# Routing of six half batches moved into the attention of a transformer layer, the gated product on VectorE in two pieces

### What is the reference?

```python
sa, ca, ga, sb, cb, gb = mod[:, 0..5]          # from silu(c) @ wmod
ga, gb = sign(g) * max(abs(g), 0.25)
h = layernorm(x) * (1 + ca) + sa
x = x + ga * attention(h) @ wo.T               # causal, softmax in float32
h = layernorm(x) * (1 + cb) + sb
xn = rms_norm(h, scale)
scores_topk, idx = top_k(xn @ w_router.T, 2)
weights = softmax(scores_topk)
down = (u * silu(gate)) @ w_down[idx].T         # u, gate = xn @ w_up[idx].T
x = x + gb * (sum(down * weights) + h)
```

### What was edited?

The separate stage `route` goes, and its work joins the attention stage. Six half batches are routed inside the groups: each engine's list of steps gets the routing steps of half h from step 24 (2h + 3) + 14 on, at fixed distances; TensorE's routing products pass through the same ring of three PSUM banks as the score products. Two half batches and the table of tiles come behind the last group. The outputs of the last batch stay in SBUF, and the reciprocals of the sums come back from DRAM broadcast over the partitions, where before a TensorE product spread them. ScalarE applies the layer norm and the final row scaling, where VectorE did; the norm's scale is multiplied into the router and up weights. The product of modulated input and gate row, made by GpSimd in one operation before, is made by VectorE in two pieces (`take_product`). The up weights are loaded and mostly split within the last groups, and all buffers are laid out anew. The core of the diff:

```diff
+HALVES, INSIDE = 2 * B, 2 * B - 2
+
+
+def first_step(h):
+
+    return STEPS * (2 * h + 3) + 14
+
+
+def halves_at(i, c, last=INSIDE):
+
+    return [(h, STEPS * i + c - first_step(h)) for h in range(last) if 0 <= STEPS * i + c - first_step(h) < 3 * STEPS + 2]
+
+
+OP_AT, XT_AT, SC_AT, RK_AT = (16, 18), (32, 34), 38, 42
+AFTER = [("op", 6, 0), ("op", 6, 1), ("op", 7, 0), ("op", 7, 1), ("xt", 6, 0), ("xt", 6, 1), ("sc", 6), ("rk", 6),
+         ("xt", 7, 0), ("xt", 7, 1), ("sc", 7), ("rk", 7)]
+
+
+def route_entries(i, c):
+
+    order = []
+    for h, rel in halves_at(i, c):
+        order += [("op", h, n) for n in range(2) if rel == OP_AT[n]] + [("xt", h, n) for n in range(2) if rel == XT_AT[n]]
+        order += [("sc", h)] if rel == SC_AT else []
+        order += [("rk", h)] if rel == RK_AT else []
+    return order
+
+
 def ring_places():
 
     order = []
@@ -107,7 +135,8 @@
             first = LEAD + 2 * (STEPS * i + c)
             order += [first, first + 1] if first < UNITS_IN_ALL else []
             order += [("turn", i + 1)] if c == TURN and i + 1 < GROUPS else []
-    return {entry: e for e, entry in enumerate(order)}
+            order += route_entries(i, c)
+    return {entry: e for e, entry in enumerate(order + AFTER)}
...
+            def begin_half(h):
+
+                b, u = divmod(h, 2)
+                if h:
+                    store_base(h - 1)
+                if u == 0:
+                    load_rows(b)
+                sp.wait_ge(o_stored[u], FREE + 16 * OUTS * G * (b + 1))
+                load_sums(h, h, H)
+                if h < INSIDE:
+                    sp.dma_start(ot_in[:], dram["o"][b, :, :, u * BLK:(u + 1) * BLK].rearrange("(c h) d s -> (h d) c s", c=KC)).then_inc(rt["ot_in"], 16)
+                load_x(h)
...
+                h = (i - 3) // 2 if i % 2 and i >= 3 else None
+                if i == GROUPS - 1:
+                    sp.wait_ge(o_stored[1], FREE + 16 * OUTS * i)
+                    load_sums(INSIDE + 1, INSIDE, 12)
+                    sp.wait_ge(rt["ms_ready"], 2 * INSIDE)
+                    return_recips(INSIDE + 1, INSIDE, 12)
+                    load_x(INSIDE + 1)
                 store_out(g, b, 0)
+                if i % G == 1:
+                    load_gate_row(i // G)
+                if h is not None:
+                    begin_half(h)
                 if nxt:
                     store_maxima((g + 1) % G, i + 1)
+                if h is not None:
+                    return_recips(h, h + (h == INSIDE), H)
+                if i == GROUPS - 1:
+                    load_up(6)
                 store_out(g, b, 1)
                 if b < B - 1:
                     sp.wait_ge(pv_done[1], FREE + NU // 2 * (i + 1))
                     load_stacks(g, b + 1)
-
+                if i == GROUPS - G:
+                    sp.wait_ge(vs_ready, NG + GROUPS)
+                    for e in range(E // 2):
+                        load_up(e)
+                    sp.wait_ge(pv_done[1], FREE + NU // 2 * (i + 1))
+                    load_up(7)
...
+                if isinstance(entry, int):
+                    ins = scores(entry, MX + v)
+                elif entry[0] == "turn":
+                    ins = maxima_rows(entry[1], MX + v)
+                elif entry[0] == "op":
+                    ins = project_out(entry[1], entry[2], MX + v)
+                elif entry[0] == "xt":
+                    ins = transpose_half(entry[1], entry[2], MX + v)
+                elif entry[0] == "sc":
+                    ins = route_scores(entry[1], MX + v)
+                else:
+                    ins = ranks(entry[1], MX + v)
                 ins.then_inc(s_done[v], 1)
+
+            def project_out(h, part, bank):
+
+                if part == 0:
+                    pe.wait_ge(rt["ot_ready"], 2 * (h + 1))
+                    pe.wait_ge(rt["wog_ready"], h // 2 + 1)
+                for n in range(2):
+                    at = (2 * part + n) * P
+                    for kc in range(KC):
+                        ins = nc.tensor.matmul(ps[:, bank, n * D:(n + 1) * D], ot(h)[:, kc, at:at + P], wog[:, kc], start=kc == 0, stop=kc == KC - 1)
+                return ins
...
+            def route_at(i, c):
+
+                for h, rel in halves_at(i, c):
+                    if rel == 25 or rel == 26:
+                        take_z(h, rel - 25)
+                    if rel == XT_AT[0] or rel == XT_AT[1]:
+                        take_transposed(h, rel // XT_AT[1])
+                    if rel == 33 or rel == 35:
+                        take_squares(h, rel // 35)
+                    if rel == 44 or rel == 45:
+                        take_xn(h, rel - 44)
+                    if rel == 46:
+                        take_ratio(h)
+                    if rel == 47:
+                        copy_xn(h)
+                m = (STEPS * i + c - STEPS * (GROUPS - 2) - 14) // 2
+                if c % 2 == 0 and 0 <= m < 2 * KC:
+                    up_high(m)
+                m = (STEPS * i + c - STEPS * (GROUPS - 1) - 5) // 2
+                if c % 2 and 0 <= m < 2 * KC:
+                    if m == 0:
+                        act.wait_ge(pv_done[1], FREE + NU // 2 * (GROUPS - 1))
+                    up_high(2 * KC + m)
...
+            def route_at(i, c):
+
+                for h, rel in halves_at(i, c):
+                    if 66 <= rel < 66 + 2 * NB:
+                        scatter(h, rel - 66)
+                for h, rel in halves_at(i, c):
+                    if rel == 22:
+                        take_rstd(h)
+                    if rel == 42:
+                        take_rrms(h)
+                if i % G == G - 1 and c == 10:
+                    weigh_out(i // G)
...
+            def modulate(h, part, term):
+
+                half = z(h)[:, 2 * part:2 * part + 2]
+                row = rows3[:, (CB - SB, 0)[term]].unsqueeze(1).broadcast_to([P, 2, D])
+                if term == 0:
+                    dve.wait_ge(rt["z_ready"], 2 * h + part + 1)
+                    if part == 0:
+                        dve.wait_ge(rt["rows_in"], 16 * (h // 2 + 1))
+                    nc.vector.tensor_tensor(half, half, row, ALU.mult).then_inc(rt["h2_half"], 1)
+                else:
+                    dve.wait_ge(rt["h2_half"], 2 * h + part + 1)
+                    nc.vector.tensor_tensor(half, half, row, ALU.add).then_inc(rt["h2_ready"], 1)
...
+            def take_product(h, part):
+
+                dve.wait_ge(rt["h2_ready"], 2 * h + part + 1)
+                if 0 < h <= INSIDE and part == 0:
+                    dve.wait_ge(rt["base_stored"], 16 * h)
+                half = slice(2 * part, 2 * part + 2)
+                nc.vector.tensor_tensor(base(h)[:, half], z(h)[:, half], rows3[:, GB - SB].unsqueeze(1).broadcast_to([P, 2, D]),
+                                        ALU.mult).then_inc(rt["product_ready"], 1)
+
+            def add_base(h, part):
+
+                dve.wait_ge(rt["product_ready"], 2 * h + part + 1)
+                half = slice(2 * part, 2 * part + 2)
+                nc.vector.tensor_tensor(base(h)[:, half], base(h)[:, half], x1(h)[:, half], ALU.add).then_inc(rt["base_ready"], 1)
...
+            def route_at(i, c):
+
+                for h, rel in halves_at(i, c, INSIDE + 1):
+                    if rel == 3:
+                        take_recips(h, h + (h == INSIDE), H)
+                    if h == INSIDE:
+                        continue
+                    if rel == 14 or rel == 15:
+                        divide(h, rel - 14)
+                    if rel == OP_AT[0] or rel == OP_AT[1]:
+                        add_x(h, rel // OP_AT[1])
+                    if rel == 19 or rel == 20:
+                        take_stats(h, rel - 19)
+                    if rel == 21:
+                        aggregate(h)
+                    if rel == 24:
+                        minus_mean(h)
+                    if rel == 28 or rel == 30:
+                        modulate(h, (rel - 28) // 2, 0)
+                    if rel == 29 or rel == 31:
+                        modulate(h, (rel - 29) // 2, 1)
+                    if rel == SC_AT:
+                        find_best(h)
+                    if rel == 40:
+                        choose(h)
+                    if rel == RK_AT:
+                        take_slots(h)
+                    if rel == 41 or rel == 44:
+                        take_product(h, rel // 44)
+                    if rel == 43:
+                        positions(h)
+                    if rel == 45:
+                        scale_gap(h)
+                    if rel == 46 or rel == 47:
+                        add_base(h, rel - 46)
+                    if rel == 48:
+                        columns(h)
+                if i == GROUPS - 1 and c == 7:
+                    take_recips(INSIDE + 1, INSIDE, 12)
+                m = (STEPS * i + c - STEPS * (GROUPS - 2) - 19) // 2
+                if c % 2 and 0 <= m < 2 * KC:
+                    up_low(m)
```

(187 more changed lines are left out.)

679 lines of the change are left out of this document (289 added, 390 removed).

### What did one profiled run look like?

One profiled execution on the slowest core, in us unless ns is written; L12 is line 12 of the kernel. 1 busy time (PEld: TensorE's weight loads), 2 busy tenths in 40 slices (PEclk: granted clock), 3 DMA queues, 4 the chain that ended last, 5 costly groups with the idle time before them and its releaser, 6 DMA issues. The chain is left out here.

```text
span 1179.2 us, 20621 instructions
## 1 busy us (share of the span) xinstructions
PE 1024.2 (87%) x6026; PEld 603.6 (51%) x6027; DVE 794.7 (67%) x2467; ACT 541.9 (46%) x866; POOL 455.3 (39%) x579
## 2 busy tenths in 40 slices
PE   4898999999999999999937887524999999999995
PEld 2454433333333333333214665413888888888884
DVE  3657688888888888888215888876555555555553
ACT  1553466666666666666821122153333333333331
POOL 1333322222222222222231677760555555555554
PEclk9999999999999999999976666555999999999998
DMA  4496284444444444440035666530444444444443
GB/s 151 141 224 148 95 126 65 65 64 65 65 65 65 66 68 65 73 57 11 16 96 194 234 233 224 190 126 19 76 81 81 81 81 82 79 83 81 78 82 50
DMA packets 84566, 116.21 MB, mean 99 GB/s; under 512 B 13609, under 2 KB 60846, under 8 KB 83346
## 3 DMA queue, kind: packets, MB, share of 16 engines
q1 hardware_dynamic: 67794, 88.30, 32.6%
q0 software_dynamic: 16704, 27.08, 12.7%
HBM read 74.40 MB, written 40.60 MB: 98 GB/s over the span
## 5 line engine op out<-in xcount | busy, mean ns | idle before, releaser
L566 ACT ACTIVATE att_prob<-att_ps 128x384 f32<-128x384 f32 (+2 forms) x384 | 298.8, 812 | 135.9 <-PE att_ps L492 131.6
L423 PE MATMUL att_ps<-att_ks,att_qs 96*128 96x512 bf16 (+3 forms) x768 | 242.9, 331 | 16.5 <-DVE att_negmax L697 12.8
L695 DVE CUSTOM_DVE_ANT_0 att_masked<-att_ps,mask 128x128 bf16<-128x128 f32 (+3 forms) x512 | 234.8, 484 | 21.7 <-PE att_ps L423 20.7
L492 PE MATMUL att_ps<-att_qs,att_ks 98*128 98x512 bf16 (+3 forms) x768 | 234.0, 328 | 1.7 <-ACT att_prob L566 1.3
L652 POOL TENSOR_SCALAR_AFFINE_SELECT att_prob<-att_prob 128x256 f32<-128x256 f32 x256 | 104.1, 407 | 338.3 <-ACT att_prob L566 336.6
L697 DVE TENSOR_REDUCE att_negmax<-att_ps 128x1 f32<-128x512 f32 x256 | 176.1, 688 | 41.8 <-PE att_ps L423 40.4
L423 PEld LDWEIGHTS att_ps<-att_ks,att_qs 96*128 96x128 bf16 x768 | 74.5, 97 | 225.2 <-issue 65.1
L469 PE MATMUL att_ps<-att_prob,att_vs 128*32 128x512 f32 (+3 forms) x1536 | 163.4, 497 | 1.9 <-POOL att_prob L652 0.8
L1428 POOL DMA_INDIRECT exp_gb<-batch_gates,exp_batch x71 | 69.6, 981 | 167.8 <-DVE exp_y L1445 89.5
L1419 POOL DMA_INDIRECT out<-exp_y,exp_token x71 | 112.9, 1590 | 29.0 <-issue 21.2
L1339 PE MATMUL exp_ps<-wuh,exp_xth 128*128 x284 | 120.1, 423 | 1.1 <-DVE exp_xtl L1450 1.1
(11 more groups left out here) (166 smaller groups left out, 1537.6 us busy)
## 6 DMA issues: line engine op xcount, KB each, us to landing
att_qs<-q_parts SPq DMA_DIRECT2D x96, 128.0 KB, 4.6
att_ks<-k_parts SPq DMA_DIRECT2D x96, 128.0 KB, 7.1
exp_x<-x_by_expert SPq DMA_DIRECT2D x71, 129.0 KB, 2.1
wu<-in_wu SPq DMA_DIRECT2D x8, 1024.0 KB, 7.4
q_parts<-prj_parts SPq DMA_DIRECT2D x16, 384.0 KB, 2.5
k_parts<-prj_parts SPq DMA_DIRECT2D x16, 384.0 KB, 2.6
prj_x<-in_x SPq DMA_DIRECT2D x8, 512.0 KB, 5.1
o_heads<-att_out_sb SPq DMA_DIRECT2D x128, 32.0 KB
```

Of the source, the lines that this page charges most:

```text
L423: return nc.tensor.matmul(ps[:, bank, 0:n], qs[g][0:PRODUCTS * DH, head, qt * P:(qt + 1) * P], ks[g][0:PRODUCTS * DH, head, k0:k0 + n], st ...
L492: ins = nc.tensor.matmul(ps[:, bank, at:at + width], ks[g][0:ROWS, head, kt * P:(kt + 1) * P], qs[g][0:ROWS, head, q0:q0 + width], start=T ...
L566: nc.scalar.activation(prob[s % 2][:, head, 0:n], ps[:, ST + 2 * (c % 2):ST + 2 * (c % 2) + 2, :].rearrange("p a n -> p (a n)")[:, 0:n], A ...
L695: return nc.vector.tensor_tensor_reduce(masked[v][:, 0:n], ps[:, bank, 0:n], keep["mask"][:, BLK - n:], -1.0, -MASKED, ALU.add, ALU.min, out)
```

### How fast was the old version?

| what | before |
|---|---|
| median of 3 runs | 1180.23 us (1179.56 to 1181.6) |
| profiled execution: time, span | 1180.96 us, 1179.2 us |
| TensorE busy | 1024.2 us (87%) |
| VectorE busy | 794.7 us (67%) |
| ScalarE busy | 541.9 us (46%) |
| GpSimd busy | 455.3 us (39%) |
| mean granted TensorE clock | 0.915 |

### Did it help?

The edit saved 1.2% of the run time.

The kernel takes 1166.55 us (median of 4 runs, 1162.95 to 1168.21) against 1179.96 us before (4 runs too): ratio 0.9883, 95% interval 0.9859 to 0.9908. It is 13.4 us faster, clear of the noise, where 63 us were forecast. That is 1.2%, under the 2% from which a kernel counts as faster here, so the outcome is "the same", and the time lies outside the range given.

The account below looks back on a forecast made before the run. The prediction took VectorE, wanting 61 us per 53 us stretch, as the attention's busier engine. It summed 1180 us + 68 us of attention growth - 133 us of routing chain = 1115 us, stated as 1117 us, range 1092 to 1148 us.

Parts of the forecast that it names:

- the direction: Whole kernel: faster, 1117 us against 1180 us; chances faster 0.91, same 0.02, slower 0.07.
- The part behind the attention: After the attention: two half batches and the table of tiles take 75 us in place of 208 us, removing 133 us.
- The attention's growth: Attention: 10 us longer per half batch, less for the sixth, 58 us, plus 10 us of waits at shared PSUM banks.
- the pace: Attention, two groups of heads: VectorE wants 61 us and TensorE 59 us in each stretch of 53 us.
- The added work: Attention, each half batch routed inside: about 15.5 us more on VectorE and about 7 us more on TensorE.
- The last group: End of the attention: the sixth half batch adds less than 10 us, as it runs where the maxima are over.
- The rival named in the prediction: Attention stalls about 24 us a half batch, last two halves take 110 us: 1226 us; slower was given 0.07.

### Why the prediction had the direction right and the size wrong

The main cause of the outcome: routing taken into the attention saves 136.9 us behind it (206.1 us became 69.2 us) but makes the attention 95.3 us longer (447.9 to 543.2 us), and a new wait before the attention takes 26.0 us of what is left. With the two small loads issued first and nothing else changed, the kernel took 1142.2 us and not 1166.6 us. That wait alone is 24 us of the 49.5 us by which the forecast of 1117 us missed; without it the time is inside the forecast's range of 1092 to 1148 us. The rest is the attention, which grew by 27 us more than the 68 us forecast, less 4 us that the part behind it saved beyond the forecast.

The part behind the attention, right. The forecast put two half batches and the table at 75 us in place of 208 us, because the 47 us of loads at the opening of the old stage and most of the 21 us at its end would go. Measured were 69.2 us. The 75 us were estimated as a whole, so only the total can be checked.

The start, missed altogether. The forecast summed busy time and had no term for what must be there before the attention's first step. The change makes both VectorE and TensorE wait, ahead of their loops, for router weights scaled on VectorE, and issues the two loads for it behind 24 loads of 128 KB. The trace after shows them issued at 159 us and landed 15 us later; issued ahead of the stacks the scale landed in 1.8 us and the wait shrank from 25.5 to 1.2 us. The Trainium skill says in "DMA: Bandwidth & Descriptors", section "Queues, rings and completion order", that each DMA engine consumes one queue's descriptors in ring order; the two landing times, 14.8 and 1.8 us for the same 1 KB, agree with it. The diff held this: the loads' place in SyncE's list and the new wait in TensorE's were both to be read there.

The attention's growth, right in kind and too small in size. The forecast was 10 us a half batch, 58 us for the six, and 10 us of waits; it turned out 95.3 us: 71.2 us for five half batches, 4.0 us for one group in which VectorE waited for the first half batch's sums, 19.8 us for the last two groups, in which the sixth is finished, and 0.3 us at the start. The step that failed is the pace: the forecast took the busier engine, VectorE, and let the attention grow by little more than what its added work exceeded its idle time (61 us of work in a stretch of 53 us). No such idle time was used up.

- The added work was sized about right: 12.7 us on VectorE for each half batch, where 15.5 us were forecast, and 8.6 us on TensorE, where 7 us were. But the pair of groups, which is the time between two half batches, grew from 57.0 to 70.5 us, by 13.5 us: more than either engine's share and less than the sum, 21.3 us. VectorE's idle time in a pair was 8.3 us and became 9.1 us, TensorE's was 1.3 us and became 6.2 us. The forecast also took the pair for 53 us, which alone changes its excess of work by about 1 us.
- Two added loads show that neither engine had room, both set against the kernel with the two small loads first. About 16 us of extra statistics on VectorE (2.7 us a half batch) cost 14.4 us, and repeated transposes on TensorE, about 9 us (1.5 us a half batch), cost 10.7 us, each known to some 4 us. The two engines do their routing at different steps of a list that a ring of three banks holds together; that this is why VectorE's idle time could not be used fits these runs, but none isolates it. VectorE's waits for the routing's own inputs are not the main reason: with these inputs taken up one to three steps later some 29 us of such waits vanished from the trace, but the attention became only 4.1 us shorter (546.7 to 542.6 us), all of it in one group in which the first half batch's sums had come late. The whole kernel gained 8.3 us.
- The last group was booked as cheap because the maxima are over. It grew by 12.8 us (28.3 to 41.1 us), with ScalarE busy 35.2 us of it, where it was 22.1 us. With the eight splits of the weights taken out of the last two groups of the kernel with the small loads first, its last group took 37.7 us in place of 44.0 us, and the part behind grew by 7.3 us, so the placing was about neutral.

The product of modulated input and gate row, in two pieces on VectorE, is not what held the gain back. Given to GpSimd again in one operation, the kernel took 1145.8 us against 1142.2 us, with overlapping intervals. VectorE was rid of 6.8 us over five half batches, but a pair of small operations of its own that read two tiles of SBUF grew from 1.4 to 7.5 us over them, each time ending just behind GpSimd's work. Three groups with the product took 34.6 to 38.8 us; in the two others GpSimd has one more operation behind the product, the pair took 2.4 to 2.5 us, TensorE waited 2.3 to 2.4 us behind it, and the group took 40 us at a granted clock of 0.87. In these two the clock also fell once before the product began (0.50 in the windows 381.63 to 384.51 and 525.13 to 527.99 us), and the cause of that stays open.

The rival named in the prediction, that every inserted step stalls the attention for its whole latency (24 us a half batch) and the last two half batches take 110 us, did not come true: a pair of groups grew by 13.5 us, and the part behind the attention took 69.2 us.

### What carries over to other kernels?

When work moves from a stage of its own into a loop in which two engines hand over to each other, do not take off the idle time that they have there. Here VectorE's idle time, 8.3 us in a pair of groups, was still there afterwards, and the pair grew by slightly more than the larger share of added work (13.5 against 12.7 us). Then look for what the moved work needs before the loop's first step: a 1 KB load behind a queue of large ones made the engines wait 26 us, and issuing it first gave back 24 us, nearly as much as the routing of two half batches costs inside the loop (13.5 us each). Before a piece of work is given to GpSimd to relieve VectorE, look at which operations of VectorE run beside it. Let in-order engines take up results a step or more after they are produced, but count only on a small part of the waiting.

### What did the runs show of the hardware?

The granted clock fell from its upper level to the lower for short times within groups, though TensorE was still busy some nine tenths of the time. In the kernel before every group of the attention ran at 1.00, most with TensorE busy 27.84 of 28.48 us, and the last one too, with 24.51 of 28.30 us. After the change, with TensorE busy 85 to 94% of them, six of the last 12 groups between stores of the maxima show 1.00 and the other six 0.95 to 0.98. TensorE's busy share of a whole group does not tell which of them will slow down. One such drop followed a wait for the sums. Windows of 3 us of the kernel with the small loads first (length, busy time of TensorE, its weight loads, VectorE, ScalarE and GpSimd, granted clock, DMA share, GB/s):

```profile
403.00:406.00 3.00, 0.83 (x4) 0.25 (x4) 1.86 (x6) 0.00 (x0) 0.41 (x1) 0.92 0.91 322
406.00:409.00 3.00, 3.00 (x14) 0.64 (x13) 1.17 (x6) 0.92 (x1) 0.41 (x1) 0.51 0.06 18
409.00:412.00 3.00, 2.81 (x21) 0.89 (x18) 2.61 (x8) 1.27 (x3) 0.81 (x2) 1.00 0.15 36
```

TensorE was busy 0.83 of 3 us while VectorE waited 2.9 us for the load of the sums, and in the next 3 us the granted clock was 0.51, which is the lower of the two levels (1.2 GHz). So this wait cost its own length and then a slower stretch behind it. In the kernel with the product on GpSimd the two groups at 0.87 show TensorE busy 35.7 us, where two groups at 1.00 show 31.9 us: 3.8 of their some 5.3 us of extra length (40.0 and 40.2 against 34.6 and 34.8 us) are TensorE's busy time.

A small VectorE operation that reads two tiles of SBUF can be held up by GpSimd. Two of them in a row took 0.29 us with GpSimd at rest, 0.85 us where GpSimd's product of 1024 elements a partition overlapped them, and 2.50 us where another GpSimd operation followed that product; in all six half batches they ended 0.05 to 0.16 us behind GpSimd's last operation. VectorE's operations that read PSUM kept their time in the same stretch (0.68 us for a maximum over 512 elements). What in the chip holds the one kind up and not the other, no run here shows.
